# A graph network kernel: the count matrix and the first graph sum in one program, the first LayerNorm in the degree stage, scatters that add to a buffer in memory

### What does this kernel compute?

```python
# layer 1: graph convolution on layernorm(x)
xw = x @ W
msgs = xw[src] * norm[:, None]            # norm = dinv[src] * dinv[dst], self loops included
agg = segment_sum(msgs, dst, n)
x = x + relu(agg + b)
# layer 2: slice attention on layernorm(x);  layer 3: four more graph sums, D^-1 A B^-1 A^T
# layer 4: two of eight experts for each token
probs = softmax(xf @ gate_w + gate_b); top2_vals, top2_idx = top_k(probs, 2)
out   = sum over the two experts e of  weight_e * (gelu(xf @ w1_e + b1_e) @ w2_e + b2_e)
x = x + out
```

### What does the change do?

**Degree stage.** The rows are loaded in five groups with a semaphore each. ACT takes the statistics of the first LayerNorm itself: 25 copies that also sum their row, then 25 squares of the centred rows that also sum theirs. DVE waits for them once and makes the reciprocal, ACT takes the root behind its two small ones, POOL makes shifts and both scalings behind its five gathers, and ACT normalises the 25 chunks and makes their high halves. The scratch tiles of the stage move from `agg_in_out` to the upper part of `weights`, since the high halves now lie in `agg_in_out`.

**Scatters that add.** `token_out` has one row for each token now. SP stores the residual there behind rows and gates, and each scatter adds to it in memory:

```diff
                 sp.dma_start(zg_dram..., Z[:, :, :]).then_inc(e_st.sem, 16)
+                sp.dma_start(y_dram[0:NP, :]..., XR[:, :, :]).then_inc(xr_st.sem, 16)
                 sp.wait_ge(e_st.sem, 16)
...
                     pool.wait_ge(y_ev.sem, n + 1)
+                    if n:
+                        pool.wait_ge(y_st[(n - 1) % 2].sem, scattered(n - 1))
+                    else:
+                        pool.wait_ge(xr_st.sem, 16)
                     for h in range(parts(n)):
                         pool.indirect_dma_start(out=y_dram, in_=yb[:, n % 2, h, :], ...,
-                            bounds_check=2 * NP + SLOTS - 1, oob_is_err=False)
+                            bounds_check=NP + SLOTS - 1, oob_is_err=True, compute_op=ALU.add)
```

More of the change, by code:

```diff
@@ L884, in matrix_block, with columns_pe @@
                              ).then_inc(a_ld[k].sem, 16)
-        def columns_pe(pe, G, k, source, first, free, loops):
+        def columns_pe(pe, k, source, free):
             for q, (fh, h) in enumerate(QUARTERS):
@@ L890, in columns_pe @@
                     free(q)
-                if k == 4 and loops:
-                    for c, lo_, hi_, at in PIECES[h]:
-                        for part in range(2):
-                            nc.tensor.matmul(bank[:, at:at + hi_ - lo_],
-                                             source[:, 5 * (G % 5) + c, part * F + fh * P:part * F + fh * P + P],
-                                             ident16[:, lo_:hi_], start=False, stop=False)
                 for c in range(5):
@@ new lines, in first_product_pe @@
+        def first_product_pe(pe, n):
+            if n % 5 == 0:
+                pe.wait_ge(c_ca.sem, c_ca.at(2 * (n // 5 + 1)))
+                pe.wait_ge(c_cd.sem, c_cd.at(2 * (n // 5 + 1)))
+            if n >= 2:
+                pe.wait_ge(p_out.sem, p_out.at(n - 1))
+            for k in range(KF):
+                last = nc.tensor.matmul(ps[5 + n % 2][:, 0:F], aggT[:, k, n % 5 * P:(n % 5 + 1) * P], gw[:, 0, k, :],
+                                        start=(k == 0), stop=(k == KF - 1))
+            last.then_inc(p_mm.sem, 1)
@@ new lines, in fold_copy_act, with fold_pe @@
+        def fold_copy_act(act):
+            act.wait_ge(fo_tr.sem, fo_tr.at(1))
+            for t in range(NPAIR):
+                nc.scalar.copy(wxT[:, t, :], ps[2 + t % 2][:, (t // 2) * F:(t // 2) * F + F]).then_inc(fo_cp.sem, 1)
+        def fold_pe(pe):
+            pe.wait_ge(fo_cp.sem, fo_cp.at(NPAIR))
+            for k in range(KF):
+                for t in range(NPAIR):
+                    nc.tensor.matmul(ps[(4, 7)[k]][:, t * P:(t + 1) * P], wxT[:, t, k * P:(k + 1) * P], pair0,
+                                     start=True, stop=True)
+            for t in range(NPAIR):
+                last = nc.tensor.matmul(ps[2][:, t * P:(t + 1) * P], colb[:, t, :], pair0, start=True, stop=True)
+            last.then_inc(fo_mm.sem, 1)
```

419 lines of the change are left out of this document (206 added, 213 removed).

### Where does the old version spend its time?

One profiled execution on the slowest core, in us unless ns is written; L12 is line 12 of the kernel. 1 busy time (PEld: TensorE's weight loads), 2 busy tenths in 40 slices (PEclk: granted clock), 3 DMA queues, 4 the chain that ended last, 5 costly groups with the idle time before them and its releaser, 6 DMA issues. The chain is left out here.

```text
span 1492.4 us, 22294 instructions
## 1 busy us (share of the span) xinstructions
PE 1323.2 (89%) x8083; PEld 905.1 (61%) x8083; DVE 628.9 (42%) x1594; ACT 370.7 (25%) x850; POOL 171.2 (11%) x209
## 2 busy tenths in 40 slices
PE   4678858999799989999999999999999827999991
PEld 4655536777555467444677764446777626888880
DVE  7689956223277636131133442312223471222224
ACT  0039956000177524010000000100122211222220
POOL 3100000000033200000000000000000003555540
PEclk9955558999899989999999999999999958999995
DMA  7104465443100030545656534458765223554447
GB/s 219 30 1 172 168 229 180 129 125 100 36 4 1 1 112 23 154 150 146 150 132 132 130 115 152 153 154 183 169 139 102 58 91 98 159 157 144 153 135 268
DMA packets 273970, 184.77 MB, mean 124 GB/s; under 512 B 172153, under 2 KB 258125, under 8 KB 273746
## 3 DMA queue, kind: packets, MB, share of 16 engines
q1 hardware_dynamic: 268338, 168.25, 39.8%
q0 software_dynamic: 5536, 15.24, 3.4%
HBM read 107.91 MB, written 37.80 MB: 98 GB/s over the span
## 5 line engine op out<-in xcount | busy, mean ns | idle before, releaser
L899 PE MATMUL bank<-weights,agg_in_out 128*128 128x320 f16 x2000 | 274.8, 299 | 0.0
L913 PE MATMUL bank<-weights 128*128 128x512 f16 x1250 | 270.3, 379 | 0.8 <-issue 0.8
L899 PEld LDWEIGHTS bank<-weights,agg_in_out 128*128 128x128 f16 x2000 | 195.6, 98 | 76.4
L913 PEld LDWEIGHTS bank<-weights 128*128 128x128 f16 x1250 | 122.1, 98 | 148.3 <-issue 1.2
L899 PE MATMUL bank<-weights 128*128 128x320 f16 x1000 | 142.5, 303 | 3.9 <-DVE weights L1298 3.9
L899 PEld LDWEIGHTS bank<-weights 128*128 128x128 f16 x1000 | 97.5, 99 | 42.4 <-issue 4.0
L719 POOL TENSOR_TENSOR shift<-shift,rstd 128x5 f32<-128x5 f32 x20 | 5.4, 272 | 1016.6 <-ACT rstd L724 1016.6
L952 DVE COPY agg_in_out<-bank 128x320 f32<-128x320 f32 x30 | 14.7, 492 | 242.4 <-PE bank L899 222.3
L643 ACT CAST weights<-bank 128x500 f32 x160 | 106.3, 720 | 36.6 <-PE bank L660 36.6
L660 PE MATMUL bank<-wn,wk 128*128 128x125 f16 x640 | 95.5, 305 | 16.5 <-DVE wn L624 5.6
L2067 PE MATMUL bank<-weights 128*128 x448 | 105.6, 384 | 1.0 <-ACT weights L2083 0.7
(11 more groups left out here) (347 smaller groups left out, 1442.6 us busy)
## 6 DMA issues: line engine op xcount, KB each, us to landing
weights<-counts_source_target SPq DMA_DIRECT2D x75, 800.0 KB, 4.6
counts_source_target<-weights SPq DMA_DIRECT2D x5, 4000.0 KB, 12.8
weights<-in_L_ffn_W SPq DMA_DIRECT2D x32, 512.0 KB
agg_in_out<-token_out SPq DMA_DIRECT2D x4, 1280.0 KB, 11.0
weights<-in_L_ffn_W SPq DMA_DIRECT2D x4, 1024.0 KB, 5.7
rows_and_gates<-normed SPq DMA_DIRECT2D x1, 3300.0 KB, 11.4
edge_windows<-edges_packed SPq DMA_DIRECT2D x1, 3129.0 KB
residual<-in_x SPq DMA_DIRECT2D x1, 3072.0 KB
```

Of the source, the lines that this page charges most:

```text
L899: last = nc.tensor.matmul(bank, source[:, 5 * k + c, part * F + fh * P:part * F + fh * P + P], MB[:, k, c, h * HALF:(h + 1) * HALF], start ...
L913: last = nc.tensor.matmul(ps[j][:, :], MB[:, k, c, j * P:(j + 1) * P], source[:, 5 * k + c, :], start=(k == 0 and c == 0), stop=(k == 4 an ...
```

### How fast was the old version?

| | |
|---|---|
| median of three timed runs | 1495.57 us (1491.65 to 1496.24) |
| profiled execution | 1494.37 us |
| its span, first to last instruction | 1492.4 us |
| PE busy | 1323.2 us (89%) |
| DVE, ACT, POOL busy | 628.9, 370.7, 171.2 us |
| mean DMA rate over the span | 124 GB/s |
| granted TensorE clock, mean | 0.909 |

### Did it help?

The edit saved 5.8% of the run time.

The changed kernel takes 1408.82 us (median of four runs, 1408.06 to 1410.52) against 1495.9 (1491.65 to 1496.75): 0.9425 of the time, 95% interval 0.9405 to 0.9445. The forecast was 1418 (1405 to 1446). The profiled execution took 1410.52, its span 1408.8, at a mean granted clock of 0.944.

The account below looks back on a forecast made before the run. DVE bounds counting, PE the first sum, with a hole between; joined, PE should bind. Profiled 1494.4 less 64.8 (degree stage, joined loop), 12.8 (adding scatters) and 0.2 (routing) gives 1416.6; with 1.2 to the median, 1418 us (1405 to 1446).

Parts of the forecast that it names:

- degree stage: First stage: ACT's statistics passes end at 47 to 57, no DVE stall; two new DVE instructions add 0.5 us.
- b = -1: Before the sum: DVE alone on the path with 32 quads (one-hot pairs for counting) and 25 low halves, 33.1 us.
- b = 0: First superblock of sum joined with counting: PE binds, 35.3 us plus 2.7 for starting at the lower clock, 38.0.
- b = 1 to 3: Middle superblocks of the joined loop: PE binds with sum, count matmuls and previous superblock's products, 39.6 us each, 118.8.
- b = 4: Last superblock of the sum: no quads, but the fold of the slice weights, 3.8 us; 36.4 us in all.
- waits of 128 quads: Joined loop: each quad brings PE a wait for two semaphores, taken as 0.03 us each, 3.8 us.
- experts to the last landing: Expert stage: four-tile loop keeps its time; the last adding scatter waits for the one before, landing at 1467, not 1463.9.
- last landing to the end: Kernel end: one 3.2 MB copy, 10.4 us to move, 0.5 to issue, 1.44 to land; 12.4 us.
- The clock's start: Start of the sum at b = 0: PE begins at the lower clock, costing 2.7 us.
- rival 3: Joined loop: PE's clock stays low as in counting, 381 us in place of 193, total 1606; chance 0.03.
- L = 4.8: Expert stage: an adding scatter's landing time in us from which POOL's chain over four tiles would bind; 2.8 was taken.
- rival 2: Expert stage: adding scatters bind, 32 us more per us of landing above 4.8, 1456 at 6; chance 0.08.

Follow-up runs that it names:

- the old tail: The changed kernel with the end of the kernel before (two rows per token, plain scatters, load of both rows, additions, stores): 1421.15 us.
- the new tail on the kernel before: The kernel before with only the new end (scatters that add onto the stored residual, then one copy to the output): 1483.52 us.
- all three edits: The changed kernel with scatters adding to the output, no POOL wait at the end, and 15 low halves moved later: 1396.98 us.

### Why was the prediction right, and where it was off?

The mechanism was right. The time lies 9 us under the forecast, inside the range. Two sums of the prediction are a little off: 32 x 0.66 is 21.1 and not 21.3, and the terms of the end make 1479.3 and not 1479.6; put right, the forecast is 0.5 us lower. Measured execution against forecast execution, 1410.5 and 1416.6:

| step | forecast | measured |
|---|---|---|
| degree stage | +0.5 | +0.15 |
| b = -1 | 33.1 | 32.8 |
| b = 0 | 38.0 | 36.3 |
| b = 1 to 3 | 118.8 | 118.9 |
| b = 4 | 36.4 | 36.3 |
| waits of 128 quads | 3.8 | 0 |
| end of the sum | 328.0 | 321.85 |
| slices through layer 3 | 0 | -1.9 |
| routing | -0.2 | +1.35 |
| experts to the last landing | +3.1 | +4.0 |
| last landing to the end | 12.4 | 12.4 |

(b = 0 is the first product of superblock 0 at 171.89, less five quads and 31 matmuls of b = 1, less 130.30.)

1. **The waits of quads** are the term that was mis-sized: 0.03 us each between bounds of 0 and 0.099, measured 0. A slot of a quad and six matmuls lasts 173.78 - 172.75 = 1.03 us, which is 6 x 0.136 + 4 x 0.054 and leaves nothing for the wait; the steady superblock takes 39.7 where 39.6 was worked out without waits. A semaphore that is already set costs PE's stream nothing there. This is 3.8 of the 6 us.
2. **The clock's start** cost some 1.2 us and not 2.7: the 2.7 us from 130.30 to 133.00 were granted 0.56, and it was 1.00 behind that. I had taken half of the 5.4 us for which the first sum before was at the lower level.
3. **A count matmul** at 0.055 and PE as the bound: right, by the doubled matmuls. **DVE's and ACT's cover**: 31 and 26 us of 39.7, where 29 and 25 were worked out.
4. **Statistics**: passes of 0.40 and 0.49 us end at 46.7, the low end of "47 to 57"; no stall. Part of this is luck: the first pass began at 23.3 and not at 21, and passes shorter than the 0.51 to 0.71 of the prediction made up for it.
5. **The clock in the joined loop** was 1.00 from 133 on. The prediction let rival 3 hang on whether PE's stream is closed; with doubled one-hots it was not, 10.9 us idle in 54.9, and the clock stayed at 1.00. The Trainium skill ("TensorE: Matmul & The Clock Gate", "A second HAM failure mode: psum-queue depth-cycling") describes a kernel that cycles through banks and, with small idle times between groups of matmuls, went back and forth between half and full clock; neither of these two loops did so.
6. **Scatters**: the sum of POOL's instruction and landing was right by two errors. I took 0.98 + 2.8 = 3.78 us; measured 1.55 + 2.2 = 3.76. What I left out is that the addition lengthens the instruction itself, and the 0.70 us in which POOL wakes up; the path to the last landing grew by 4.0 us and not 3.1. The point from which scatters bind is nearer than L = 4.8: with seven scatters of 1.6 and four landings of 2.2 + 0.7 POOL needs 22.8 of 26.2 us, 24.4 with the median landing (4.2 - 1.6 = 2.6), if all gathers fall into the landings. That the loop kept its time was less safe than the 8% of rival 2 says.
7. **The end**: 12.41 us measured for a copy put at 12.4. The Trainium skill ("DMA: Bandwidth & Descriptors", "Anatomy of one DMA") gave 9.3 for the copy; its bytes moved within 9, between 1397 and 1406, but the end did not come 3 us sooner: 2.8 us follow in which hardly a byte is moved. The measurement decides for the sum from rows, but its total came out in part by luck: it put 10.4 us to the moving of the bytes and 1.4 to the landing, and nothing to the end of the program, of which some 5.7 us pass even without a copy in the kernel that adds to the output.
8. **Routing** lost 1.35 us, where a gain of 0.2 was forecast. PE's 50 matmuls there, before and after, in PE's timelines:

```profile
1230.65 5.06 PE L1912 MATMUL bank<-agg_in_out,weights 128*128 128x168 f16 x50 [19.76 <-DVEq L1759]
```

```profile
1157.61 6.63 PE L1963 MATMUL bank<-agg_in_out,weights 128*128 128x168 f16 x50 [19.63 <-DVEq L1811]
```

   They start at 0.50 in both, and only the place where the clock rises differs: before it was 0.95 from 1233 to 1235.8, after 0.50 until 1162. It is not the new store: with the old tail, which has none, they took 6.5 us, with the new tail on the kernel before 5.3. Of the eleven kernels here that have the joined loop, eight took 6.3 to 6.6 us and three 5.3 to 5.5 (plain scatters, squares four times, all three edits); the two without it took 5.1 and 5.3. So nothing in the change forces the late rise, but whether it makes it more frequent stays open. Of the 1.9 us from the slices through layer 3, 1.5 fall in layer 3's first pass, whose first 10 us were granted 0.80 before and 1.00 after; I have no run that tells more of it.
9. **From profile to median**: I added 1.2 us, as before. The profiled execution after was the slowest of its four, 1.7 above the median. That is the other 2.9 us.

### What carries over to other kernels?

Two loops with different bounds, one engine waiting in the one and free in the other, can be run as one if the intermediate result fits on chip: add up the busy time of the engine that will bind, and check that each other engine's list fits under it slot by slot; here this gave the steady superblock to within 0.3%, with the waits left out. A price taken between far bounds, for a wait or a fixed cost, should be pinned by a nearby row first; the largest miss here was the price of a wait that had long been fulfilled. Before counting on a transfer's removal at the end of a program, ask what else lies beside it: 5.6 of the copy's 12.4 us were there anyway.

### What did the runs show of the hardware?

- A scatter that adds takes POOL 1.59 us per instruction, a plain one of the same rows 1.03. It lands 3.7 us after its start at the earliest and 4.2 in the median, the plain one after 2.4 and 3.6. (The kernel that adds to the output and drops slots without a token has 2.7 and 4.3.)
- After the last adding scatter has landed, some 5.7 us pass to the end of the program if nothing else is left to do, with no engine and no DMA at work in the profile (an estimate: the last landing is put 3.8 us after the start, as the one before it).
- PE kept the upper clock level with 10.9 of 54.9 us idle in short pieces between groups of long matmuls, and lost it while it ran only count matmuls of 125 columns with a wait after every four (0.65 over 184 to 196.6, 0.50 behind that).
